# Joining the query stage of a cross-attention, differential-attention and routed-FFN kernel to the program behind it

## The chip, the cores and the metric

The kernel runs on one NeuronCore of a Trainium2 chip. The metric is the device time of one launch in microseconds (us), as the median of the runs. The kernel before takes 2628.18 us (three runs, 2627.98 to 2628.78). A profile of one execution shows when each instruction of each engine ran. The engines are PE (matrix products), DVE (vector), ACT (scalar, used for copies and exponentials), POOL (GpSimd) and SP (which issues the transfers). PEld is the loading of weights into PE.

## The reference, cut to what matters

```python
# x: (64, 32, 512)   ctx: (64, 257, 512)
h = layernorm(x)                       # "first norm": over the last 512 values of each of the 2048 tokens
q = rope(h @ Wq.T)                     # 16 heads of 32, rotated by cos and sin of the position
k = rope(ctx @ Wk.T);  v = ctx @ Wv.T  # 257 context tokens for each of the 64 batches
x = x + softmax(q k^T / sqrt(32)) v @ Wo.T          # cross-attention
x = x + differential_attention(layernorm(x))        # 8 heads of 2 x 128
x = x + routed_and_shared_ffn(layernorm(x))         # two routed experts and a shared one
```

Everything is float32. The change concerns the first norm, the query projection, the keys and values of the 257th context token ("last tokens") and the splitting of the first contexts; what stands behind them is not touched.

## The kernel before, in words

A float32 product is made in three passes of TensorE: each operand is split into a high part (`hi`, a copy by ACT to the rounded type float32r) and a low part (`lo`, the rest, a subtraction by DVE or POOL), and `three_pass` (line 113 of the profile) adds hi x hi, hi x lo and lo x hi over the four slices of 128 of the inner size. A product of 512 columns is thus 12 matmuls.

Tokens are handled in 4 groups (`GROUPS`) of 512, each of 4 tiles (`GT`) of 128 tokens; the 512 features are 4 slices (`KT`).

The program has three blocks one after the other, and every engine ends one before any engine begins the next:

- A first block of SP alone issues the transfers of `ident`, `cos_k` and `sin_k` (lines 2121 to 2123).
- `block_a` is the query stage. SP loads `x` in groups of 1 MB, with `Wq` behind the first group, then `Wk`, the last tokens and two contexts (lines 308 to 317). For each group DVE takes the statistics of the four tiles, ACT the square root, DVE the reciprocal and the normed rows (`Norm.vector_stats`, `Norm.scalar_sd`). PE turns them by transposes into two banks of PSUM, `turned[0]` and `turned[1]`; the third tile waits until the first has been split by ACT and DVE (`scalar_hi`, `vector_lo`). PE turns group g ahead of the four products of group g-1 (`query`), two banks `proj` taking turns. DVE multiplies each product by cos and shuffles its halves (`rope`), POOL multiplies the shuffled copy by sin and adds (lines 342 and 346), and SP stores the queries to HBM. POOL also makes the low parts of the four weights (line 332): `Wq` at the start, and one more after each of the first three groups. Ahead of the last group's four products PE makes the keys and values of the last tokens: 96 matmuls of 64 columns (`last_ps`), waiting for the low parts of `Wk` and `Wv`.
- `block_bcd` is all the rest. It begins with the splits of the first context (ACT line 999, DVE line 1586) and goes on with 32 phases (one for each pair of batches), in which PE projects keys and values (`project`, lines 113), scores, turns and attends; then the other two stages. It has a first-pass form of its norm, `variances` on DVE and `rstd` on POOL (a power of -0.5, line 891), which the query stage does not use.

In each block the order of an engine's work is the order in which it is written, and semaphores are the only waits between engines.

Of the kernel before, what the change touches and what calls it, by code (L numbers as in the profile page):

```python
# [29 lines left out]
P = 128  # L30
# [41 lines left out]
def f32(ap):  # L72

    return ap.bitcast(F32)
# [42 lines left out]
class Norm:  # L117

    CHAIN = 4

    def __init__(self, name, sb, pb, sem, x, ident):
        self.x, self.ident = x, ident
        self.stats = sb(name + "_stats", [P, GT, BN])
        self.mean_sum = sb(name + "_mean_sum", [P, GT])
        self.mean_gap = sb(name + "_mean_gap", [P, GT])
        self.means = [sb(f"{name}_mean{i}", [P, GT]) for i in range(2)]
        self.gap_sq = sb(name + "_gap_sq", [P, GT])  # L130
        self.var_sum = sb(name + "_var_sum", [P, GT])
        self.sd = sb(name + "_sd", [P, GT])
        self.rstds = [sb(f"{name}_rstd{i}", [P, GT]) for i in range(2)]
        self.eps = sb(name + "_eps", [P, 1])
        self.xn = [sb(f"{name}_xn{i}", [P, GT, D]) for i in range(2)]
        self.turned = [pb(f"{name}_turned{i}", [P, KT, P]) for i in range(2)]
        self.chain = sem(name + "_chain")
        self.eps_set = sem(name + "_eps_set")
        self.var_ready = sem(name + "_var_ready")
        self.sd_ready = sem(name + "_sd_ready")  # L140
        self.xn_ready = sem(name + "_xn_ready")
        self.turn_done = sem(name + "_turn_done")
        self.hi_ready = sem(name + "_hi_ready")
        self.lo_ready = sem(name + "_lo_ready")

    def start(self, dve):
        dve.memset(self.eps[:, :], EPS).then_inc(self.eps_set, 1)

    def vector_stats(self, dve, g):
        mean, rstd = self.means[g % 2], self.rstds[g % 2]  # L150
        for s in range(GT):
            ins = dve.bn_stats(self.stats[:, s, :], self.x[:, g * GT + s, :])
        ins.then_inc(self.chain, 1)
        dve.wait_ge(self.chain, g * self.CHAIN + 1)
        dve.tensor_tensor(self.mean_sum[:, :], self.stats[:, :, 1], self.stats[:, :, 4], ALU.add)
        dve.tensor_tensor(self.mean_gap[:, :], self.stats[:, :, 1], self.stats[:, :, 4], ALU.subtract)
        dve.tensor_tensor(self.var_sum[:, :], self.stats[:, :, 2], self.stats[:, :, 5], ALU.add).then_inc(self.chain, 1)
        dve.wait_ge(self.chain, g * self.CHAIN + 2)
        dve.tensor_scalar(mean[:, :], self.mean_sum[:, :], 0.5, None, ALU.mult)
        dve.tensor_tensor(self.gap_sq[:, :], self.mean_gap[:, :], self.mean_gap[:, :], ALU.mult).then_inc(self.chain, 1)  # L160
        dve.wait_ge(self.chain, g * self.CHAIN + 3)
        dve.scalar_tensor_tensor(self.var_sum[:, :], self.gap_sq[:, :], D / 4.0, self.var_sum[:, :], ALU.mult, ALU.add)\
            .then_inc(self.var_ready, 1)
        dve.wait_ge(self.sd_ready, g + 1)
        dve.reciprocal(rstd[:, :], self.sd[:, :]).then_inc(self.chain, 1)
        dve.wait_ge(self.chain, g * self.CHAIN + 4)
        for s in range(GT):
            ins = dve.tensor_scalar(self.xn[g % 2][:, s, :], self.x[:, g * GT + s, :],
                                    mean[:, s:s + 1], rstd[:, s:s + 1], ALU.subtract, ALU.mult)
        ins.then_inc(self.xn_ready, 1)  # L170

    def scalar_sd(self, act, g):
        act.wait_ge(self.var_ready, g + 1)
        act.activation(self.sd[:, :], self.var_sum[:, :], ACT.Sqrt, bias=self.eps[:, :], scale=1.0 / D).then_inc(self.sd_ready, 1)

    def tensor_turn(self, pe, g):
        pe.wait_ge(self.xn_ready, g + 1)
        for s in range(GT):
            if g * GT + s >= 2:
                pe.wait_ge(self.lo_ready, g * GT + s - 1)  # L180
            for k in range(KT):
                mm = pe.transpose(self.turned[s % 2][:, k, :], self.xn[g % 2][:, s, k * P:(k + 1) * P], self.ident[:, :])
            mm.then_inc(self.turn_done, 1)

    def scalar_hi(self, act, g, hi):
        for s in range(GT):
            act.wait_ge(self.turn_done, g * GT + s + 1)
            act.activation(hi(s), self.turned[s % 2][:, :, :], ACT.Copy).then_inc(self.hi_ready, 1)

    def vector_lo(self, dve, g, hi, lo):  # L190
        for s in range(GT):
            dve.wait_ge(self.hi_ready, g * GT + s + 1)
            dve.tensor_tensor(lo(s), self.turned[s % 2][:, :, :], f32(hi(s)), ALU.subtract).then_inc(self.lo_ready, 1)


# [71 lines left out]
def block_a(nc, sb, pb, sem, io, x, ident, cos_k, sin_k, key_last, value_last, weights, const_loaded, ctx_raw, ctx_loaded):  # L267


    names = ("Wq", "Wk", "Wv", "Wo")  # L270
    wq = (sb("wq_hi", [P, KT, D], F32R), sb("wq_lo", [P, KT, D], F32R))
    split = {"Wq": wq, "Wk": weights[0], "Wv": weights[1], "Wo": weights[2]}
    w_raw = [sb(f"w_raw{i}", [P, KT, D]) for i in range(2)]
    norm = Norm("n1", sb, pb, sem, x, ident)
    xt = [(sb(f"xt_hi{i}", [P, KT, GROUP], F32R), sb(f"xt_lo{i}", [P, KT, GROUP], F32R)) for i in range(2)]
    last_raw = sb("last_raw", [P, KT, BATCH])
    last_hi, last_lo = sb("last_hi", [P, KT, BATCH], F32R), sb("last_lo", [P, KT, BATCH], F32R)
    last_sin = sb("last_sin", [P, KT, BATCH])
    cos_part = [sb(f"cos_part{i}", [P, GROUP]) for i in range(2)]
    sin_part = [sb(f"sin_part{i}", [P, GROUP]) for i in range(2)]  # L280
    queries = sb("queries", [P, KT, GROUP])
    proj = [pb(f"proj_a{i}", [P, D]) for i in range(2)]
    last_ps = pb("last_ps", [P, 2, KT, BATCH])

    x_loaded = [sem(f"x_loaded{g}") for g in range(GROUPS)]
    w_loaded = [sem(f"w_loaded_{n}") for n in names]
    w_hi = sem("w_hi")
    w_lo = sem("w_lo")
    last_loaded = sem("last_loaded")
    last_hi_ready = sem("last_hi_ready")  # L290
    last_lo_ready = sem("last_lo_ready")
    q_done = sem("q_done")
    q_halves = sem("q_halves")
    q_sin = sem("q_sin")
    q_ready = sem("q_ready")
    last_done = sem("last_done")
    last_step = sem("last_step")
    last_ready = sem("last_ready")
    q_stored = [sem(f"q_stored{t}") for t in range(KT)]

    with nc.Block() as block:
        @block.sync
        def _(sp):
            x_v = io["x"].rearrange("(t p) d -> p t d", p=P)
            ctx_v = io["ctx_main"].rearrange("(k p) n -> p k n", p=P)

            def load_w(n):
                sp.dma_start(w_raw[n % 2][:, :, :], io[names[n]].rearrange("(k p) n -> p k n", p=P)).then_inc(w_loaded[n], 16)
# [5 lines left out]
            load_w(1)  # L314
            sp.dma_start(last_raw[:, :, :], io["ctx_last"].rearrange("(k p) n -> p k n", p=P)).then_inc(last_loaded, 16)
            for r in range(2):
                sp.dma_start(ctx_raw[r][:, :, :], ctx_v[:, :, r * 2 * TKM:(r + 1) * 2 * TKM]).then_inc(ctx_loaded[r], 16)
            for g in range(GROUPS):
                if g < 2:
                    sp.wait_ge(w_lo, g + 1)  # L320
                    load_w(g + 2)
                for t in range(KT):
                    sp.wait_ge(q_ready, g * KT + t + 1)
                    sp.dma_start(io["queries"][:, t, g * GROUP:(g + 1) * GROUP], queries[:, t, :]).then_inc(q_stored[t], 16)
            for t in range(KT):
                sp.wait_ge(q_stored[t], 16 * GROUPS)

        @block.gpsimd
        def _(gp):
            def split_lo(n):  # L330
                gp.wait_ge(w_hi, n + 1)
                gp.tensor_tensor(split[names[n]][1][:, :, :], w_raw[n % 2][:, :, :], f32(split[names[n]][0][:, :, :]),
                                 ALU.subtract).then_inc(w_lo, 1)
# [1858 lines left out]
```

## Time and profile before

| what | value |
|---|---|
| median of the runs | 2628.18 us |
| the profiled execution's own time | 2631.53 us |
| its span on the core | 2629.4 us |
| PE busy | 2551.5 us, 97% of the span |
| DVE, ACT, POOL busy | 45%, 31%, 31% |
| first product of the query stage begins | 35.76 us after the span's start |
| first product behind the query stage begins | 129.69 us |

The span is the time from the first to the last instruction of the profiled execution; 2.13 us of its own time lie around it. A busy share of the whole span says little about a stage of 130 us, so the stage is read by the order of its instructions and by the granted clock of PE (1.00 is 2.4 GHz, 0.50 is 1.2 GHz).

### The profile page before, as it was taken

Reading aid. Unit: us, or ns where it says so; the run is one execution under the profiler, and the core shown is the slowest. Engines: PE = TensorE matmul, PEld = TensorE weight load, DVE = VectorE, ACT = ScalarE, POOL = GpSimd, SP = SyncE. Lnnn points to the kernel's source line nnn. Section 1 sums busy time; section 2 is a strip of 40 time slices with the busy share of each in tenths; the row PEclk is TensorE's granted clock in tenths of the full one; section 3 lists DMA queues with packets and bytes.
Section 4 is the critical chain, followed back from the end, with each engine's and each line's share of the span. In section 5 each row is a group of like instructions: output and inputs, shape, how many; then the busy total and the mean of one; then the engine's idle time right before and its main releaser. Section 6 shows DMA issues by size and latency. Waiting matters only on the chain.

```text
span 2629.4 us, 50503 instructions
## 1 busy us (share of the span) xinstructions
PE 2551.5 (97%) x21584; PEld 2124.8 (81%) x21584; DVE 1185.8 (45%) x2279; ACT 825.1 (31%) x1829; POOL 825.6 (31%) x566
## 2 busy tenths in 40 slices
PE   3899999999999999999999999999999999999998
PEld 3787888888888887888888888888778888878887
DVE  6355555555555556433333333345533444353233
ACT  2133433433433434333333333333223232331110
POOL 2644334344344343011011011012343333342232
PEclk9899999999999999999999999999999999999999
DMA  5121111111111110131011011001132332331012
GB/s 183 60 75 37 54 36 36 54 36 42 48 36 42 48 38 18 50 121 37 21 49 37 21 49 37 13 19 49 63 130 96 128 128 103 114 144 46 27 33 96
DMA packets 69497, 161.39 MB, mean 61 GB/s; under 512 B 21668, under 2 KB 22180, under 8 KB 62119
## 3 DMA queue, kind: packets, MB, share of 16 engines
q1 hardware_dynamic: 61046, 109.14, 12.6%
q0 software_dynamic: 8320, 50.34, 5.4%
q8 instruction: 104, 1.70, 0.3%
q14 instruction: 27, 0.21, 0.0%
HBM read 140.06 MB, written 24.12 MB: 62 GB/s over the span
## 4 chain that ended last, share of the span: by engine, by line
PE 89%; DVE 3%; ACT 1%; POOL 1%; issue 1%; DMA 0%; DVEq 0%; SPq 0%; ACTq 0%
PE proj L113 66%; PE attention L113 12%; PE attention L1252 2%; PE attention L1241 2%; PE turned L113 2%; PE turned L1265 1%; PE turned L1354 1%; DVE w_lo L224 1%; PE attention L1330 1%; PE attention L1344 1%; ACT w_hi L220 1%; POOL xn_slots_dram L934 1%; DVE relu L248 0%; PE turned L1234 0%; DMA xn<-xn_slots_dram 0%
## 5 line engine op out<-in xcount | busy, mean ns | idle before, releaser
L874 POOL TENSOR_TENSOR sin_b<-sin_b,sin_k 128x512 f32<-128x512 f32 x128 | 198.8, 1553 | 509.1 <-DVE sin_b L1601 509.0
L257 POOL TENSOR_TENSOR hidden_lo<-relu,hidden_hi 128x512 fp32r<-128x512 f32 (+1 forms) x144 | 211.6, 1474 | 404.4 <-ACT hidden_hi L253 404.0
L253 ACT ACTIVATE hidden_hi<-relu 128x512 fp32r<-128x512 f32 (+1 forms) x144 | 87.6, 608 | 538.4 <-DVE relu L248 538.4
L113 PE MATMUL attention<-w_hi,hidden_hi 128*128 128x512 f32 x544 | 215.5, 396 | 6.8 <-DVE w_lo L224 4.2
L994 ACT ACTIVATE values<-proj 128x512 f32<-128x512 f32 x128 | 78.2, 611 | 433.9 <-PE proj L113 433.9
L113 PE MATMUL proj<-ctx_hi,wk_hi 128*128 128x512 f32 x512 | 203.3, 397 | 10.0 <-DVE ctx_lo L1586 9.9
L903 POOL TENSOR_TENSOR c_rms_inv<-c_mean_sq,neg_half 128x4 f32<-128x4 f32 x32 | 44.1, 1377 | 537.9 <-DVE c_mean_sq L1694 537.9
L113 PE MATMUL attention<-w_lo,hidden_hi 128*128 128x512 f32 x544 | 212.4, 390 | 0.0
L113 PE MATMUL attention<-w_hi,hidden_lo 128*128 128x512 f32 x544 | 212.2, 390 | 0.0
L113 PE MATMUL proj<-xt_hi,w_qk_hi 128*128 128x512 f32 x512 | 202.9, 396 | 0.4 <-issue 0.4
L113 PE MATMUL proj<-wv_hi,ctx_hi 128*128 128x512 f32 x512 | 203.0, 396 | 0.0
L113 PE MATMUL proj<-ctx_hi,wk_lo 128*128 128x512 f32 x512 | 200.4, 391 | 0.0
L113 PE MATMUL proj<-ctx_lo,wk_hi 128*128 128x512 f32 x512 | 200.3, 391 | 0.0
L113 PE MATMUL proj<-xt_hi,w_qk_lo 128*128 128x512 f32 x512 | 199.8, 390 | 0.0
L113 PE MATMUL proj<-wv_hi,ctx_lo 128*128 128x512 f32 x512 | 199.5, 390 | 0.0
L113 PE MATMUL proj<-wv_lo,ctx_hi 128*128 128x512 f32 x512 | 199.5, 390 | 0.0
L113 PE MATMUL proj<-xt_lo,w_qk_hi 128*128 128x512 f32 x512 | 199.4, 389 | 0.0
L1052 ACT ACTIVATE qk<-proj 128x512 f32<-128x512 f32 x128 | 76.6, 598 | 356.1 <-PE proj L113 356.1
L867 POOL TENSOR_TENSOR ctx_lo<-ctx_raw,ctx_hi 128x512 fp32r<-128x512 f32 x124 | 169.2, 1391 | 0.0
L1732 DVE SCALAR_TENSOR_TENSOR x_res<-proj,c_rms_inv,x_res 128x512 f32<-128x512 f32 x128 | 95.9, 749 | 149.1 <-PE proj L113 149.1
L1598 DVE TENSOR_TENSOR cos_b<-proj,cos_k 128x512 f32<-128x512 f32 x128 | 88.3, 690 | 157.8 <-PE proj L113 157.8
L1005 ACT ACTIVATE probs<-attention,neg_max 128x256 f32<-128x256 f32 x256 | 118.4, 489 | 125.9 <-DVE last_above L1619 125.9
(270 smaller groups left out, 6010.6 us busy)
## 6 DMA issues: line engine op xcount, KB each, us to landing
ctx_raw<-in_ctx_main_dram SPq DMA_DIRECT2D x32, 1024.0 KB, 5.7
w_qk_raw<-in_w_qk_dram SPq DMA_DIRECT2D x8, 1024.0 KB, 5.3
idle_w<-in_w_dram SPq DMA_DIRECT2D x32, 256.0 KB
w_raw<-in_w_dram SPq DMA_DIRECT2D x8, 1024.0 KB, 4.9
x_res<-in_x_dram SPq DMA_DIRECT2D x4, 1024.0 KB, 12.1
queries_dram<-queries SPq DMA_DIRECT2D x16, 256.0 KB, 2.0
q_pair<-queries_dram SPq DMA_DIRECT2D x32, 128.0 KB, 5.5
w_v_raw<-in_w_v_dram SPq DMA_DIRECT2D x8, 512.0 KB, 4.5
```

Of the source, the lines that this page charges most:

```text
L113: mm = pe.matmul(out, a, b, start=start and n == 0, stop=stop and n == len(passes) - 1)
L253: act.activation(self.split[n % 2][0][:, m, 0:width], self.relu[m % 2][:, 0:width], ACT.Copy).then_inc(self.hi_ready, 1)
L257: gp.tensor_tensor(self.split[n % 2][1][:, m, 0:width], self.relu[m % 2][:, 0:width], f32(self.split[n % 2][0][:, m, 0:width]), ALU.subtract)\
L867: gp.tensor_tensor(ctx_lo[par][:, k, :], ctx_raw[par][:, k, :], f32(ctx_hi[par][:, k, :]), ALU.subtract)\
L874: gp.tensor_tensor(part, part, sin_k[:, 0:TKM].unsqueeze(1).broadcast_to([P, 2, TKM]), ALU.mult)\
L994: act.activation(values[par][:, m, :], proj[m % 2][:, :], ACT.Copy).then_inc(v_ready, 1)
L1005: ins = act.activation(probs[b][:, r, :], scores[:, r, b, :], ACT.Exp, bias=neg_max[:, b, r:r + 1], scale=X_SCALE, accum_out=row_sum[:, b, ...
L1052: act.activation(dst, proj[m % 2][:, :], ACT.Copy).then_inc(c_proj_read, 1)
L1241: mm = pe.matmul(scores[t * TQ:(t + 1) * TQ, r, b, :], q_pair[par][rows, t, b * TQ:(b + 1) * TQ], keys[rows, t, b, :], start=True, stop=Tr ...
L1252: mm = pe.transpose(turned[:, n, r, c, :], probs[b][:, 2 * half + r, c * P:(c + 1) * P], ident[:, :])
L1598: dve.tensor_tensor(cos_part[t % 2][:, :].rearrange("p (b k) -> p b k", k=TKM), proj[t % 2][:, :].rearrange("p (b k) -> p b k", k=TKM), co ...
L1732: dve.scalar_tensor_tensor(x[:, g * GT + s, :], proj[s % 2][:, :], c_rms_inv[:, s:s + 1], x[:, g * GT + s, :], ALU.mult, ALU.add).then_inc ...
```

## The change

`block_a`, `Norm` and the block of constants go; their work becomes the head of what was `block_bcd`, now `program`, in one block, with buffers laid over ones that are used later.

- **Loads.** The first group of `x` is loaded in four tiles, each with a semaphore; the first is the first transfer of the program, then `ident`, the other three, `Wq`, `cos_k`, `sin_k`, and the rest. A context and `Wv` follow when the low part of `Wq` is made, the second context behind the first stored queries.
- **First norm.** DVE takes each tile's statistics as it lands (`a_stats`), then `a_variances`; POOL makes the reciprocal root (`a_rstd`, in place of ACT's root and DVE's reciprocal); DVE makes the normed rows (`a_normed`).
- **Turned rows in four banks.** `a_turn` has a bank for each tile (`ln_place(1, s)`) and waits only for the split of the same tile of the group before.
- **Order.** PE: products 0, 1, 2 of group g, the turning of group g+1, product 3 of group g. DVE puts statistics, variances, normed rows and low parts of group g+1 around the four `rope` of group g. POOL makes `a_rstd(g + 1)` behind the first query sum of group g, and a weight's low part at the end of groups 0, 1 and 3.
- **Last tokens.** The 96 small matmuls are cut into 48 for the keys ahead of the last group and 48 for the values behind it.
- **First contexts.** ACT and DVE split the first context before the last group's `rope`.

```diff
-            for g in range(GROUPS):
-                sp.dma_start(x[:, g * GT:(g + 1) * GT, :], x_v[:, g * GT:(g + 1) * GT, :]).then_inc(x_loaded[g], 16)
-                if g == 0:
-                    load_w(0)
+            for s in range(GT):
+                sp.dma_start(x[:, s, :], x_v[:, s, :]).then_inc(tile_loaded[s], 16)
+                if s == 0:
+                    sp.dma_start(ident[:, :], io["ident"]).then_inc(const_loaded, 16)
+            load_w(0)
...
+            gp.wait_ge(neg_half_set, 1)
+            a_rstd(0)
+            w_split_lo(0)
+            gp.wait_ge(const_loaded, 16 * CONSTS)
+            for g in range(GROUPS):
+                q_sum(g, 0)
+                if g + 1 < GROUPS:
+                    a_rstd(g + 1)
+                for t in range(1, KT):
+                    q_sum(g, t)
+                if g < 2:
+                    w_split_lo(g + 1)
+                if g == 1:
...
+                    gp.tensor_tensor(last_lo[:, :, :], last_raw[:, :, :], f32(last_hi[:, :, :]), ALU.subtract).then_inc(last_lo_ready, 1)
+            w_split_lo(3)
...
+            w_split_hi(0)
+            a_hi(0)
+            a_hi(1)
+            w_split_hi(1)
...
+            def a_turn(g):
+                pe.wait_ge(ln_xn_ready, g + 1)
+                for s in range(GT):
+                    if g:
+                        pe.wait_ge(ln_lo_ready, GT * (g - 1) + s + 1)
+                    for k in range(KT):
+                        mm = pe.transpose(ln_place(1, s)[:, k, :], a_xn[g % 2][:, s, k * P:(k + 1) * P], ident[:, :])
+                    mm.then_inc(ln_turn_done, 1)
...
-            norm.tensor_turn(pe, 0)
-            for g in range(1, GROUPS):
-                norm.tensor_turn(pe, g)
-                if g == 1:
-                    pe.wait_ge(w_lo, 1)
-                query(g - 1)
+            a_turn(0)
+            for g in range(GROUPS - 1):
+                query(g, (0, 1, 2))
+                a_turn(g + 1)
+                query(g, (3,))
+            last_tokens(0)
+            query(GROUPS - 1, range(KT))
+            last_tokens(1)
...
+            a_stats(0)
+            a_variances(0)
+            a_normed(0)
+            a_lo(0)
+            dve.wait_ge(const_loaded, 16 * CONSTS)
+            for g in range(GROUPS - 1):
+                a_stats(g + 1)
+                rope(g, 0)
+                a_variances(g + 1)
+                rope(g, 1)
+                a_normed(g + 1)
+                rope(g, 2)
+                a_lo(g + 1)
+                rope(g, 3)
+            for k in range(KT):
+                dve.wait_ge(ctx_hi_ready, k + 1)
+                dve.tensor_tensor(ctx_lo[0][:, k, :], ctx_raw[0][:, k, :], f32(ctx_hi[0][:, k, :]), ALU.subtract)\
+                    .then_inc(ctx_lo_ready, 1)
...
+            for t in range(KT):
+                rope(GROUPS - 1, t)
```

The products, transposes, sums and stores are the same in number and size as before. The other lines of the diff only raise the counts for which the later norms wait.

## Rows read from the trace of the kernel before

**Rows 1.** The page's first part: busy time of each engine, share, instructions.

```profile
PE 2551.5 (97%) x21584; PEld 2124.8 (81%) x21584; DVE 1185.8 (45%) x2279; ACT 825.1 (31%) x1829; POOL 825.6 (31%) x566
```

**Rows 2.** Stretches: length, busy by engine, then PE's granted clock, DMA share, GB/s.

```profile
49.70:61.00 11.30, 0.00 (x0) 0.00 (x0) 10.80 (x18) 1.27 (x3) 7.52 (x4) 0.66 0.34 106
89.94:94.30 4.36, 4.36 (x41) 4.36 (x40) 1.35 (x3) 0.00 (x0) 4.28 (x4) 1.00 0.22 87
94.30:111.40 17.10, 17.10 (x70) 16.03 (x70) 1.60 (x5) 0.00 (x0) 5.80 (x3) 0.50 0.06 24
119.90:129.70 9.80, 0.01 (x1) 0.01 (x1) 3.88 (x9) 3.22 (x7) 3.85 (x4) 0.77 0.32 98
129.70:135.30 5.60, 5.60 (x13) 4.44 (x14) 0.25 (x5) 1.04 (x3) 0.00 (x0) 0.50 0.86 238
129.70:2629.40 2499.70, 2472.50 (x21232) 2057.47 (x21232) 1122.64 (x2143) 803.17 (x1798) 765.69 (x525) 1.00 0.18 58
```

**Rows 3.** Timeline up to the first product: start, duration, engine, line, operation.

```profile
0.73 0.39 SPq L2121 DMA_DIRECT2D ident<-in_ident_dram  x1
...
2.47 0.39 SPq L311 DMA_DIRECT2D x_res<-in_x_dram  x1
...
2.91 0.50 SPq L308 DMA_DIRECT2D w_raw<-in_Wq_dram  x1
...
9.21 2.47 DVE L152 BATCH_NORM_STATS2 n_stats<-x_res 128x6 f32<-128x512 f32 x4 [6.60 <-DMA x_res<-in_x_dram]
...
12.57 1.28 ACT L174 ACT_TABLE_LOAD   x1 [12.57 <-DVE n_var_sum L162]
...
14.07 1.89 ACT L359 ACTIVATE wq_hi<-w_raw 128x2048 fp32r<-128x2048 f32 x1
...
16.05 4.65 POOL L332 TENSOR_TENSOR wq_lo<-w_raw,wq_hi 128x2048 fp32r<-128x2048 f32 x1 [15.60 <-ACT wq_hi L359]
...
35.76 0.77 PE L113 MATMUL proj_a<-xt_hi,wq_hi 128*128 128x512 f32 x1
```

**Rows 4.** Transfers: issuer, count, KB each, us from issue to landing.

```profile
w_raw<-in_Wq_dram SPq DMA_DIRECT2D x1, 1024.0 KB, 8.8
```

**Rows 5.** Timeline of PE: second and third product begin, eight transposes.

```profile
40.46 0.39 PE L113 MATMUL proj_a<-xt_hi,wq_hi 128*128 128x512 f32 x1
...
43.18 0.39 PE L113 MATMUL proj_a<-xt_hi,wq_hi 128*128 128x512 f32 x1
...
48.62 1.03 PE L182 MATMUL n_turned<-ident,n_xn 128*128 128x128 f32 x8
```

**Rows 6.** Timeline of POOL: one query's sum, two low parts.

```profile
42.16 1.29 POOL L342 TENSOR_TENSOR sin_part<-sin_part,sin_k 128x512 f32<-128x512 f32 x1 [21.46 <-DVE sin_part L415]
43.53 1.30 POOL L346 TENSOR_TENSOR queries<-cos_part,sin_part 128x512 f32<-128x512 f32 x1
...
52.88 4.50 POOL L332 TENSOR_TENSOR wk_lo<-w_raw,wk_hi 128x2048 fp32r<-128x2048 f32 x1
...
84.57 0.75 POOL L352 TENSOR_TENSOR last_lo<-last_raw,last_hi 128x256 fp32r<-128x256 f32 x1
```

**Rows 7.** Timeline of DVE from 48 to 64 us.

```profile
48.89 0.69 DVE L413 TENSOR_TENSOR cos_part<-proj_a,cos_k 128x512 f32<-128x512 f32 x1 [1.37 <-PE proj_a L113]
...
49.51 0.73 DVE L415 STREAM_SHUFFLE sin_part<-proj_a 128x512 f32<-128x512 f32 x1
...
52.94 4.46 DVE L157 TENSOR_TENSOR n_var_sum<-n_stats 128x4 f32<-128x4 f32 x1
...
58.44 1.91 DVE L168 TENSOR_SCALAR n_xn<-x_res,n_mean,n_rstd 128x512 f32<-128x512 f32 x4
```

**Rows 8.** The later norms: instructions that write `ln_rstd` (min/median/max ns), then POOL and DVE at 1833 us.

```profile
L891 POOL TENSOR_TENSOR ln_rstd<-ln_var,neg_half x6: 1002/1006/2310, 1000.2 to 1847.2; 128x4 f32<-128x4 f32 x5, 128x12 f32<-128x12 f32 x1
...
1833.56 1.16 POOL L903 TENSOR_TENSOR c_rms_inv<-c_mean_sq,neg_half 128x4 f32<-128x4 f32 x1
...
1833.69 1.91 DVE L1792 TENSOR_SCALAR xn<-x_res,ln_mean,ln_rstd 128x512 f32<-128x512 f32 x4
```

More of the change, by code:

```diff
@@ L114, in three_pass @@
     return mm
[L117 to L193, printed above, removed]
@@ L564, in block_bcd @@
     c_scores = attention[:, :, 2 * DH:2 * DH + 2 * TQ].rearrange("p j (i k) -> p i j k", k=TQ)
+    tile_loaded = [sem(f"tile_loaded{s}") for s in range(GT)]
+    x_loaded = [sem(f"x_loaded{g}") for g in range(GROUPS)]
+    a_w_loaded = [sem(f"w_loaded_{n}") for n in names]
+    a_w_hi = sem("w_hi")
+    a_w_lo = sem("w_lo")
+    neg_half_set = sem("neg_half_set")
+    last_loaded = sem("last_loaded")
+    last_hi_ready = sem("last_hi_ready")
+    last_lo_ready = sem("last_lo_ready")
+    last_done = sem("last_done")
+    last_step = sem("last_step")
+    q_done = sem("q_done")
+    q_halves = sem("q_halves")
+    q_sin = sem("q_sin")
+    q_ready = sem("q_ready")
+    q_stored = [sem(f"q_stored{t}") for t in range(KT)]
     q_loaded = [sem(f"q_loaded{i}") for i in range(2)]
@@ L1032, in phase @@
                 value_out(r, 1, par)
+                if first and par == 0:
+                    for t in range(KT):
+                        act.wait_ge(q_stored[t], 16 * GROUPS)
                 exps(r, 0)
@@ new lines, in a_variances, with a_normed @@
+            def a_variances(g):
+                variances(g, slice(g * GT, (g + 1) * GT))
+            def a_normed(g):
+                dve.wait_ge(ln_rstd_ready, g + 1)
+                if g >= 2:
+                    dve.wait_ge(ln_turn_done, GT * (g - 1))
+                for s in range(GT):
+                    t = g * GT + s
+                    ins = dve.tensor_scalar(a_xn[g % 2][:, s, :], x[:, t, :], ln_mean[:, t:t + 1], ln_rstd[:, t:t + 1],
+                                            ALU.subtract, ALU.mult)
+                ins.then_inc(ln_xn_ready, 1)
@@ new lines, in a_lo, with rope @@
+            def a_lo(g):
+                for s in range(GT):
+                    dve.wait_ge(ln_hi_ready, g * GT + s + 1)
+                    dve.tensor_tensor(a_xt[g % 2][1][:, :, s * P:(s + 1) * P], ln_place(1, s),
+                                      f32(a_xt[g % 2][0][:, :, s * P:(s + 1) * P]), ALU.subtract).then_inc(ln_lo_ready, 1)
+            def rope(g, t):
+                n = g * KT + t
+                if n >= 2:
+                    dve.wait_ge(q_ready, n - 1)
+                dve.wait_ge(q_done, n + 1)
+                dve.tensor_tensor(cos_part[t % 2][:, :].rearrange("p (b q) -> p b q", q=TQ),
+                                  proj[t % 2][:, :].rearrange("p (b q) -> p b q", q=TQ), cos_q, ALU.mult)
+                dve.stream_shuffle(sin_part[t % 2][:, :], proj[t % 2][:, :], SHUFFLE_HALVES).then_inc(q_halves, 1)
@@ L1840, in _ @@
             phases(dve, phase)
-            variances(0, EARLY)
+            variances(GROUPS, EARLY)
             lam_sum(1)
@@ L1869, in _ @@
             add_output(PAIRS // 2 - 1)
-            variances(1, LATE)
+            variances(GROUPS + 1, LATE)
             normed(2)
```

318 lines of the change are left out of this document (132 added, 186 removed).

## The prediction, made before the changed kernel ran

> **What bounds the kernel now.** I read the page's first part, then the stretches, then the timeline of the first 130 us engine by engine. PE is busy for 97% of the span [rows 1], so time can only be won where PE waits or runs at the lower of its two clocks (1.2 against 2.4 GHz). Behind 129.70 us it is busy for 2472.5 of 2499.7 us [rows 2], and the change leaves that part's work alone. What is left is the query stage. Its PE work at the full clock is small: a product takes 2.72 us (from 40.46 to 43.18), a group's 16 transposes 2.06 us (eight in 1.03) [rows 5], the 96 small matmuls 10.2 us (41 in 4.36) [rows 2]. That makes 16 x 2.72 + 4 x 2.06 + 10.2 = 62 us of the 129.7. The other 68 us are waits and lower clock: the first product begins only at 35.76 [rows 3]; PE idles for 11.3 us from 49.70, where DVE's statistics were held for 4.46 us by a sum that began just after POOL's low part of Wk and ended with it [rows 2, 6, 7]; it idles again for the 9.8 us between the blocks [rows 2]. After both of these idles the clock stood at 0.50. It also fell during the small matmuls and stayed at 0.50 from 94.30 to 111.40 [rows 2].
>
> The sum is made against the profiled span of 2629.4 us. Its execution took 2631.53 us, 0.13% above the median of 2628.18; I take the saving off the median. About 0.2% (5.3 us) is what a measurement of this kernel can tell from no change.
>
> **The start.** Two chains lead to the first product. For Wq: before, it was issued at 2.91 and took 8.8 us to land, so 11.7 [rows 3, 4]. Now x is the first transfer, at 0.73 instead of 2.47 [rows 3], and the two tables come behind Wq. Wq is still issued at about 2.9 (sixth in the queue), so the least gain is nothing; I take the 1.8 us by which its predecessors move, hence 9.9, and as the other bound twice that, 8.1. Then ACT's table load 1.28, hi 1.89, POOL's lo 4.65 [rows 3]: 17.8. For the norm: x at 9.21 less 1.74 is 7.5; last tile's statistics 0.7 (a quarter of 2.47, and its start), seven small steps about 1.0 (my estimate, at 0.15 each), the power 1.0 [rows 8], normed rows 1.91 [rows 7], sixteen transposes at the lower clock 4.1, the last tile's hi and lo 1.3 (estimate: a DVE pass over 512 columns is 0.69 [rows 7], ACT's a quarter of 1.89 and its start): 17.5. The first product begins at 17.85 against 35.76, bounds 17.5 and 19.6 (Wq landing as before). The four banks remove the wait of the third tile for the first; ACT's root leaves the chain and POOL's power enters it, at about the same price.
>
> **Group 0.** The first product is still at the lower clock, 4.7 us (35.76 to 40.46) [rows 3, 5], then two at 2.72: 22.55, 25.3, 28.0. The turning of group 1 waits for its normed rows, and these wait for POOL: DVE's rope ends 1.35 us after the first product (0.69 and 0.73, overlapping) [rows 7], at 23.95; POOL's query sum takes 2.67 from 24.1 (42.16 to 44.83) [rows 6], to 26.75. DVE's variances collide with it. Their operands lie in SBUF like those of the sum that POOL held for 4.46 us [rows 7]; a few may slip in between two POOL instructions, so they end between 25 and 27.2. I take 27.2, the nearest row being the held one. Then rope(0, 1) to 28.55, normed rows to 30.5, transposes to 32.55, product 3 to 35.3. PE idles for 2.5 us, too short beside the idles of the rows for me to charge a fall of the clock; if it falls, 2 to 3 us more.
>
> **Groups 1 and 2.** This is the new bound. POOL's low part of Wk, then of Wv, stands between the last sum of one group and the first of the next, and the next norm's power stands behind that. Counted from the end E of product 3: rope 1.4, sum 2.8 with its start (E + 4.2), low part 4.55 (E + 8.75) [rows 6], next first sum 2.7 (E + 11.45), end of the variances 0.45, rope 1.35, normed rows 1.91: transposes begin at E + 15.2. PE has three products until then, 8.2 us, and idles for 7.0. Without the collision, power (1.0) and normed rows follow the sum directly and it is E + 14.4. After 7 us of idle I charge the lower clock: 4.1 for the transposes and 1.5 more of the 5.6 us that PE spent at 0.50 after the 9.8 us idle [rows 2], so product 3 takes 3.4. One round is 15.2 + 4.1 + 3.4 = 22.7: 58.0, and with last_lo (0.75 [rows 6]) 81.5. Were the clock kept, each round would be 2.7 shorter. The low parts of groups 0 and 1 were ready when wanted, so nothing else is late: ACT's high parts, the stores and the transfers have 10 us or more to spare in this walk.
>
> **Last group.** 48 small matmuls 5.1 us (86.6), four products 10.9 (97.5), 48 more 5.1: the first key product begins at 102.6 instead of 129.7. POOL's low part of Wo ends at 97.5 + 4.2 + 4.6 = 106.3; the first sine of the keys is wanted at 102.6 + 2.7 + 1.4 = 106.7, so it is hidden, by 0.4 us; each us without that cover would be a us of POOL, of which the two banks absorb the first few. The splits of the first context and the barrier, which made the 9.8 us, lie behind products now: ACT makes the high parts after group 3's rows, DVE's four low parts (0.69 each [rows 7], up to twice that against POOL's sums) run during the small matmuls and product 0.
>
> **Clock in the small matmuls.** Before, it fell after 4.36 us of them [rows 2]. Each half lasts 5.1, so it may fall in either. In the first, 0.7 us and about 2.6 of the next product are lost (12 matmuls at 0.50 until 111.40 [rows 2]): 3.3. In the second, 0.7; and the key products start at the lower clock as they do now. If it does not fall there, the 2.8 us lost from 129.70 to 135.30 come back. Both fall: 27.1 - 3.3 - 0.7 = 23.1 saved; one: 26.4 or 26.6; none: 29.9. I take one. Saved: 26.5 us, so 2601.7.
>
> **A rule against the change.** Row: at 1833 us DVE's four normed rows began while a POOL instruction was under way and took 1.91 us, as they do alone [rows 7, 8]. The Trainium skill, "SBUF — State Buffer", section "Who interferes with whom", counts tensor_scalar among the operations that can take the port pair shared with GpSimd, so that the second to issue blocks until the first ends. By that the normed rows would be held by the query sum beside them; the row does not agree, since DVE was not longer. The sum stands by the row.
>
> **Rivals.**
> *Normed rows held by POOL* (0.08). In each of three rounds two POOL instructions of 1.3 us [rows 6] may stand in the way of four rows: up to 2.6 x 3 = 7.8 more, 2609.5. For it: the sum held for 4.46 us; against it: the rows at 1833 us. (The rule above would make it so.)
> *Clock kept through the 7 us idles* (0.12). Two rounds at 2.7 less: 2596.3. Against it: both longer idles ended at 0.50 [rows 2]; nothing between 2.5 and 9.8 us was seen.
> *The earlier start is not there* (0.12). The tiles or Wq land no sooner and Wq's low part ends at 20.7 as now (16.05 + 4.65): 2.9 less, 2604.6.
> *PE never leaves the lower clock* (0.02), the case on the other side. With an idle in each round, PE might stay at 0.50 until the key products. Then 17.85 + 3 x 5.44 + 4.1 + 5.44 = 43.7; two rounds of 15.2 + 9.5 and 0.75 make 93.9; 10.2 + 21.8 + 10.2 more is 136.1, 6.4 us later than now: 2634.6. It decides only if the clock stays down for nearly all of the stage. Against it: it rose after every cold start before.
> *Forecast* (0.66): 2601.7, itself from 2598 to 2606.
>
> **How the numbers follow.** The likeliest case gives 2601.7. The range 2595 to 2610 takes in the kept clock, no fall in the small matmuls (2598.3), both falls (2605.1), the late start and the held rows; left out are combinations of several. Faster by over 0.2% needs 5.3 us, and all cases but one save at least 18: 0.96 faster, 0.02 within, 0.02 slower.
>
> **What would show it.** Right: the first product near 18; PE idle for some 7 us ahead of the turnings of groups 2 and 3 with POOL at a weight's low part in the middle of it, and less ahead of group 1's; no idle ahead of the key products, which begin near 103 to 106; about 2500 us from there to the end. Wrong: an idle of PE that ends with a transfer; normed rows of more than 1.9 us; a first sine of the keys that waits for Wo's low part; a longer remainder.

## The result, and the profile after

The changed kernel takes 2610.52 us in its first four runs (2606.22, 2608.01, 2613.03, 2613.49), against 2628.48 for the kernel before in the same session (four runs, 2627.98 to 2629.61). The ratio is 0.993, with a 95% interval of 0.9913 to 0.9947. That is 18.0 us saved where 26.5 were forecast, and half a microsecond above the range. Five more runs of the same kernel (k1_again below) have a median of 2608.83; the median of all nine is 2608.8, which lies inside the range, so that the first four lie above it is in part chance. The profiled execution is the fastest of the nine: 2606.22 us, with a span of 2604.3.

The page's first part, which answers to [rows 1]:

```profile
PE 2542.1 (98%) x21584; PEld 2117.5 (81%) x21584; DVE 1201.1 (46%) x2278; ACT 823.5 (32%) x1824; POOL 830.8 (32%) x570
```

PE has the same 21584 matmuls and is busy for 9.4 us less, so it ran them at the lower clock for less time. The other 15.7 us of the span are waits that are gone.

The stretches of the changed kernel, in the columns of [rows 2] (busy times in the order PE, PEld, DVE, ACT, POOL): the remainder from the first key product on, rounds 0, 1 and 2 (each to the end of its product 3), the three parts of the last group, and then four stretches at the lower clock.

```profile
107.44:2604.30 2496.86, 2469.84 (x21233) 2054.91 (x21232) 1123.33 (x2145) 800.83 (x1794) 768.78 (x526) 1.00 0.17 59
17.02:35.50 18.48, 14.51 (x65) 12.24 (x66) 15.45 (x28) 4.40 (x6) 8.97 (x7) 0.91 0.65 243
35.50:58.90 23.40, 14.85 (x66) 12.48 (x65) 20.49 (x31) 4.21 (x6) 15.99 (x10) 0.78 0.27 90
58.90:82.70 23.80, 14.77 (x67) 12.44 (x65) 20.97 (x31) 4.71 (x9) 16.67 (x11) 0.78 0.25 89
82.70:88.85 6.15, 6.15 (x50) 6.15 (x49) 5.88 (x7) 1.55 (x1) 3.21 (x2) 0.84 0.07 29
88.85:102.17 13.32, 13.32 (x52) 10.81 (x51) 5.34 (x13) 0.00 (x0) 6.36 (x5) 0.82 0.10 37
102.17:107.44 5.27, 5.27 (x49) 5.27 (x49) 1.36 (x3) 2.19 (x4) 5.05 (x5) 0.99 0.25 94
...
28.90:32.30 3.40, 2.86 (x14) 2.87 (x15) 2.65 (x7) 1.20 (x3) 1.51 (x2) 0.50 0.20 77
...
46.00:56.20 10.20, 3.94 (x18) 3.84 (x19) 9.23 (x16) 2.02 (x4) 7.21 (x6) 0.50 0.13 51
...
86.90:93.70 6.80, 6.80 (x22) 5.74 (x22) 3.06 (x6) 0.00 (x0) 0.64 (x1) 0.50 0.10 39
107.44:110.80 3.36, 3.36 (x10) 2.59 (x10) 0.67 (x6) 0.00 (x0) 3.36 (x1) 0.50 0.31 91
```

In rounds 1 and 2 PE mostly waits for one turning: it is busy for 14.8 of 23.4 and 23.8 us, and the clock stands at 0.50 for 10.2 us of each (46.00 to 56.20 above, 69.90 to 80.10 in the next).

The chain of waits shows what a round waits for. Columns: start, duration, what; `attention` from L1284 are the transposes, `turned` the small matmuls.

```profile
12.19 2.81 PE attention L1284 x12
...
17.02 3.02 PE proj L113 x12
...
26.03 3.36 DVE xn L1752 x3
...
29.44 3.33 PE attention L1284 x16
32.77 2.77 PE proj L113 x12
...
52.27 3.67 PE attention L1284 x16
55.94 2.93 PE proj L113 x12
...
76.07 3.68 PE attention L1284 x16
79.74 2.96 PE proj L113 x12
82.70 6.15 PE turned L113 x48
```

Timeline of DVE: the normed rows of groups 0, 1 and 2, and the first step of the variances of round 1. A bracket tells how long the engine was idle before, and what ended that.

```profile
10.13 1.92 DVE L1752 TENSOR_SCALAR xn<-x_res,ln_mean,ln_rstd 128x512 f32<-128x512 f32 x4 [1.24 <-POOL ln_rstd L697]
...
25.57 3.81 DVE L1752 TENSOR_SCALAR xn<-x_res,ln_mean,ln_rstd 128x512 f32<-128x512 f32 x4
...
40.48 3.82 DVE L1658 TENSOR_TENSOR ln_mean_sum<-ln_stats 128x4 f32<-128x4 f32 x1
...
48.41 3.79 DVE L1752 TENSOR_SCALAR xn<-x_res,ln_mean,ln_rstd 128x512 f32<-128x512 f32 x4
```

Timeline of POOL over the same time.

```profile
25.75 1.48 POOL L710 TENSOR_TENSOR sin_b<-sin_b,sin_k 128x512 f32<-128x512 f32 x1 [0.22 <-DVE sin_b L1769]
27.32 1.32 POOL L714 TENSOR_TENSOR queries<-cos_b,sin_b 128x512 f32<-128x512 f32 x1
...
39.69 4.59 POOL L701 TENSOR_TENSOR wk_lo<-w_raw,wk_hi 128x2048 fp32r<-128x2048 f32 x1
...
48.60 1.47 POOL L710 TENSOR_TENSOR sin_b<-sin_b,sin_k 128x512 f32<-128x512 f32 x1 [0.23 <-DVE sin_b L1769]
50.14 1.32 POOL L714 TENSOR_TENSOR queries<-cos_b,sin_b 128x512 f32<-128x512 f32 x1
```

The rows of group 0 begin when POOL is idle and take 1.92 us, as in [rows 7, 8]. Those of groups 1 and 2 have a query's two POOL instructions beside them and take 3.8; so do those of group 3 (3.79, from 72.22). The single instructions of the 16 rows (count, then shortest, median and longest in ns) show that it is not an even slowing:

```profile
L1752 DVE TENSOR_SCALAR xn<-x_res,ln_mean,ln_rstd x16: 534/542/1486, 10.1 to 75.5; 128x512 f32<-128x512 f32 x16
```

In each of the three rounds two of the four rows take 1.48 us and the other two 0.54: each of the two POOL instructions cost one row 0.94 us. The variances of round 1 stand still until POOL's low part of Wk is done, which the forecast had. The sign that the prediction named as one against it, rows of more than 1.9 us, is there in all three rounds. The key products begin at 107.44, behind the 103 to 106 that it named as a sign for it.

### The profile page after: what moved, and what is told of

Same layout as the page of the kernel before. It is cut to its first block, busy times and chain, and to the rows that moved or that the text cites. A ratio compares the mean times of both kernels' runs of the same rounds, so it can differ in the third digit from the quotient of the medians.

```text
span 2604.3 us, 50488 instructions
## 1 busy us (share of the span) xinstructions
PE 2542.1 (98%) x21584; PEld 2117.5 (81%) x21584; DVE 1201.1 (46%) x2278; ACT 823.5 (32%) x1824; POOL 830.8 (32%) x570
## 4 chain that ended last, share of the span: by engine, by line
PE 92%; DVE 5%; ACT 1%; POOL 1%; issue 1%; DMA 1%; SPq 0%; DVEq 0%; ACTq 0%; POOLq 0%
PE proj L113 67%; PE attention L113 13%; PE attention L1117 2%; PE turned L113 2%; PE attention L1106 2%; PE turned L1130 2%; PE turned L1219 1%; DVE w_lo L145 1%; PE attention L1195 1%; PE attention L1209 1%; ACT w_hi L141 1%; POOL xn_slots_dram L773 1%; PE attention L1284 1%; DVE xn L1752 0%; DVE relu L169 0%
```

## The experiments

All medians below stand against the kernel before on the same chip; its medians there were 2628.62, 2628.44 and 2629.22 us, so the sessions agree within 0.8 us. In a first session ran k1 to k4, in a second k5 to k8, in a third k9 to k11. The changed kernel itself ran beside k2 to k4 only (k1), so what is said of k5 to k11 against it (2608.8) compares two sessions.

**The changed kernel once more (k1_again),** with no edit.

> The changed kernel unchanged, once more. Its four executions lay 7 us apart (2606.2 to 2613.5), those of the kernel before 1.6 us. Theory: the differences are in TensorE's clock; the changed stage has five short idles or stretches of small matmuls, and how many of them end at 0.50 differs from execution to execution. Then this profile shows falls at other places than the profiled execution before it, the time goes with the number of microseconds at 0.50 (half of them are lost), and the stretch behind the first key product is 2497 to 2500 us. Rival: a transfer (x, Wq or the stores of queries) lands later in some executions; then an idle of PE ends with a transfer and the granted clock is the same. Expected 2606 to 2614.

2608.83 us (2606.9 to 2609.24), ratio 0.9921 (0.9908 to 0.9935). Its profiled span is 2607.3, 3.0 us longer than the one above. From the chain of waits:

```profile
17.18 4.88 PE proj L113 x12
```

The first product ran at the lower clock here, as the forecast had it (4.7), where the profiled execution above found PE already up (3.02). The turning of group 1 begins 2.0 us later (31.46), the key products 2.5 (109.94). A fall of the clock that the execution above lacks is there too, at 1901.9 us for 3.4 us. The other falls are the same in number and length, and up to the key products no idle of PE ends with a transfer in either.

**POOL's low parts moved behind the next norm's power (k2_pool_late).**

```diff
                 if g + 1 < GROUPS:
                     a_rstd(g + 1)
-                for t in range(1, KT):
-                    q_sum(g, t)
-                if g < 2:
-                    w_split_lo(g + 1)
-                if g == 1:
+                if g in (1, 2):
+                    w_split_lo(g)
+                if g == 2:
...
+                for t in range(1, KT):
+                    q_sum(g, t)
```

> POOL makes the low parts of Wk and Wv behind the power of the next norm, in groups 1 and 2, in place of ahead of the next group's first query sum. Theory (the round is set by POOL): from product 3 to the next turning it is rope 1.4, query sum 2.8, first sum of the next group 2.7, rest of the variances 0.45, rope 1.35, normed rows 3.8 (held) = 12.5 in place of 16.7, so each of two rounds is about 4.2 us shorter, first key product near 99, time some 8 us less. Rival (DVE's own work or the clock sets the round): the same work stands in DVE's queue, the round stays above 22 us and the time within 2 us of the changed kernel.

2608.59 us (2607.76 to 2614.01), ratio 0.9927 (0.9913 to 0.994): no gain. The low part is out of the way of the variances, whose last step now ends at 46.86, 8.0 us behind product 3 where it was 11.7. But DVE's rows issue right behind the same power, and the low part takes them instead. Timeline of DVE, then of POOL:

```profile
46.69 0.17 DVE L1668 TENSOR_SCALAR ln_var<-ln_var_all 128x4 f32<-128x4 f32 x1
...
48.00 7.96 DVE L1752 TENSOR_SCALAR xn<-x_res,ln_mean,ln_rstd 128x512 f32<-128x512 f32 x4
```

```profile
47.93 4.50 POOL L701 TENSOR_TENSOR wk_lo<-w_raw,wk_hi 128x2048 fp32r<-128x2048 f32 x1
52.38 1.45 POOL L710 TENSOR_TENSOR sin_b<-sin_b,sin_k 128x512 f32<-128x512 f32 x1
```

Single rows, as above:

```profile
L1752 DVE TENSOR_SCALAR xn<-x_res,ln_mean,ln_rstd x16: 532/1212/4705, 11.2 to 78.6; 128x512 f32<-128x512 f32 x16
```

The rows last 6.05 us longer than alone: one row is held by the low part for 4.2 us, and two by the sum behind it for 0.94 each. My expectation had counted the order of POOL's work and left out that the rows stand in it.

**POOL waits for the rows ahead of the second sum (k3_pool_waits).**

```diff
                     a_rstd(g + 1)
+                    gp.wait_ge(ln_xn_ready, g + 2)
                 for t in range(1, KT):
```

> POOL waits for a group's normed rows before it begins the second query sum. Theory (the four normed rows are held by POOL's sum beside them, 3.8 us in place of 1.9): the rows take 1.92 us again, each of three turnings begins 1.9 us earlier, POOL has 2 us and more of idle later in the round to make up for it, and the time is 4 to 6 us less than the changed kernel's. Rival (the rows are slow for another reason, or POOL's delay comes back through the rings): rows stay at 3.8 us, or the ropes wait for POOL, and the time is the same or longer.

2604.89 us (2602.68 to 2605.86), ratio 0.991 (0.9895 to 0.9925), 3.9 us less than the changed kernel beside it, with no run of either inside the other's spread. The rows take 1.91 us again; the turnings begin at 30.07, 49.64 and 72.52, although in this execution the first product began later (17.86) and at the lower clock (4.70).

**The first group of x in one transfer (k4_one_load),** and `ident` ahead of it. DVE waits for that one transfer where it waited for each tile.

```diff
-            for s in range(GT):
-                sp.dma_start(x[:, s, :], x_v[:, s, :]).then_inc(tile_loaded[s], 16)
-                if s == 0:
-                    sp.dma_start(ident[:, :], io["ident"]).then_inc(const_loaded, 16)
+            sp.dma_start(ident[:, :], io["ident"]).then_inc(const_loaded, 16)
+            sp.dma_start(x[:, 0:GT, :], x_v[:, 0:GT, :]).then_inc(tile_loaded[0], 16)
             load_w(0)
```

> The first group of x in one transfer, behind ident, in place of four tiles. Theory (the first product waits for the norm, which begins with the tile that lands last): statistics of all four tiles follow the landing, 2.5 us in place of 0.7, and the first product begins about 2 us later, near 19; the time is 2 us longer. Rival (Wq's chain sets the first product): Wq's low part ends near 17 as now and the first product is within 0.5 us of 17.0.

2613.0 us (2611.16 to 2616.56), ratio 0.9942 (0.9929 to 0.9956): 4.2 us more than the changed kernel, where I expected 2. The power begins at 10.38 instead of 9.04, 1.3 us later, and ACT's high part of Wq 1.0 us earlier (9.32 for 10.34). So POOL's low part of Wq begins just ahead of the rows and holds them. Timelines of DVE and POOL:

```profile
11.46 6.09 DVE L1750 TENSOR_SCALAR xn<-x_res,ln_mean,ln_rstd 128x512 f32<-128x512 f32 x4 [1.24 <-POOL ln_rstd L695]
```

```profile
11.42 4.48 POOL L699 TENSOR_TENSOR wq_lo<-w_raw,wq_hi 128x2048 fp32r<-128x2048 f32 x1
```

So the first product begins at 22.76, 5.7 us later than at the top. In the changed kernel the rows begin 2.2 us ahead of the low part (10.13 and 12.33) and are done before it. In group 0 of k2, where the low part began 0.3 us before the rows were done, they still took 1.91 us.

**Both edits of POOL's order (k5_late_waits):** k2, with the wait of k3 ahead of the low part.

> POOL makes the next norm's power, waits for its normed rows, and only then makes the low part of Wk (group 1) or Wv (group 2) and the other sums. Theory (what the move of the low parts won was taken back by the normed rows, which the low part held for 8.0 us): rows take 1.92 us, the first round's turning begins 11 us behind product 3 in place of 16.7, PE idles for 3 us in place of 8.5; POOL's sums now come late in group 2, so the second round wins less. First key product 99 to 103, time 2598 to 2602. Rival (the rows are not what holds the round): time as that of the kernel in which the low parts alone are moved, 2608.

2595.5 us (2592.95 to 2596.97), ratio 0.9871 (0.9856 to 0.9886): 13 us less than the changed kernel and 2.5 below what I expected. The turning of group 3 begins at 65.30 instead of 76.07. Alone k2 gave nothing and k3 gave 4; together they free the variances and the rows.

**The 96 small matmuls in one piece (k6_uncut).**

```diff
             last_tokens(0)
-            query(GROUPS - 1, range(KT))
             last_tokens(1)
+            query(GROUPS - 1, range(KT))
```

> All 96 small matmuls of the last tokens ahead of the last group's products, as in the kernel before; all else as changed. Theory (a long stretch of small matmuls lowers the clock once and keeps it low): 48 more matmuls at 0.50 cost 5 us, the fall behind the second half goes, so the first key product is at full clock (3 us back at most) but waits for the last products' read: 2 to 5 us longer than the changed kernel, about 2612. Rival (the cut is worth nothing, since each half ends at a fall too): within 1 us of the changed kernel.

2614.84 us (2613.22 to 2617.8), ratio 0.9947 (0.9934 to 0.9961), 6 us more, a little over what I expected. The stretches of k6, in the columns as above:

```profile
86.92:91.50 4.58, 4.58 (x43) 4.58 (x41) 4.32 (x6) 1.60 (x1) 2.81 (x2) 0.99 0.00 0
91.50:108.60 17.10, 17.10 (x69) 15.94 (x69) 2.84 (x6) 0.00 (x0) 0.41 (x1) 0.50 0.04 15
```

The clock falls 4.58 us into them and stays down for 17.1 us, as it did before the change [rows 2]. Cut in two it was down for 6.8. From the first small matmul to the first key product it is 31.4 us, where the changed kernel has 24.7. Half of the difference of 10.3 at the lower clock is 5.1, and 1.5 us more is an idle of PE ahead of the first key product at 118.30, which waits for DVE's last shuffle.

**Two banks for the turned rows (k7_two_banks).** The third tile waits for the split of the first, as before the change.

```diff
-                    if g:
-                        pe.wait_ge(ln_lo_ready, GT * (g - 1) + s + 1)
+                    if g * GT + s >= 2:
+                        pe.wait_ge(ln_lo_ready, g * GT + s - 1)
...
-                        mm = pe.transpose(ln_place(1, s)[:, k, :], a_xn
+                        mm = pe.transpose(ln_place(1, s % 2)[:, k, :], a_xn[g % 2][:, s, k * P:(k + 1) * P], ident[:, :])
...
```

> Turned rows in two banks, each third tile waiting for the split of the first; all else as changed. Theory (turning at the lower clock is nearly as slow as the splits, so the wait is short): each of four turnings 0.5 to 1 us longer, time 1 to 3 us longer, 2610 to 2612. Rival (the banks carry the gain of the stage): 2 us and more a turning, 8 us or more in all.

2613.84 us (2612.15 to 2616.47), ratio 0.9943 (0.993 to 0.9957), 5 us more, which is more than I expected. Timeline of PE, one turning:

```profile
59.50 1.97 PE L1284 MATMUL attention<-ident,xn 128*128 128x128 f32 x8 [8.54 <-DVE xn L1752]
62.03 1.97 PE L1284 MATMUL attention<-ident,xn 128*128 128x128 f32 x8 [0.56 <-DVE x_lo L1759]
```

The turning lasts 4.5 us instead of 3.7. Four times 0.8 explain 3.3 of the 5; the rest is open.

**PE's idles filled (k8_filled).** This adds matmuls whose result nothing reads.

```diff
                 query(g, (0, 1, 2))
+                if g:
+                    for i in range(24):
+                        pe.matmul(out_bank, a_w[0][0][:, i % KT, 0:P], a_xt[g % 2][0][:, i % KT, :], start=True, stop=True)
                 a_turn(g + 1)
```

> As the changed kernel, with 24 matmuls of 512 columns that nobody reads put into PE's idles ahead of the turnings of groups 2 and 3 (added work, 5.4 us in idles of 8.5). Theory (the clock that falls in these idles costs time behind them): no fall there, the transposes take 2.1 us in place of 3.7 and product 3 2.7 in place of 2.9, 1.8 us in each of two rounds, time 3 to 4 us shorter, about 2605. Rival (the clock in the turnings is hidden by ACT's and DVE's splits behind them, which set when the next products begin): no difference.

2607.86 us (2606.42 to 2609.01), ratio 0.9922 (0.9908 to 0.9935), 1.0 us less than k1, which their spreads don't tell from nothing, where I expected 3 to 4. Timeline of PE, round 1:

```profile
43.28 5.60 PE L1314 MATMUL turned<-x_hi,wq_hi 128*128 128x512 f32 x24
52.11 3.28 PE L1284 MATMUL attention<-ident,xn 128*128 128x128 f32 x16 [3.23 <-DVE xn L1755]
```

The clock still fell, at 52.8 for 3.4 us instead of 46.0 for 10.2, and 3.23 us of idle were left ahead of the turning. The turning took 3.28 instead of 3.67. So the theory was not put to the test in full. In the changed kernel PE is busy for 3.9 of the 10.2 us at the lower clock; the rest lies in the idle and costs nothing. What a turning at the full clock would give is seen in k3, where the first took 1.97.

**k5 with the small matmuls in lots of 24 (k9_mixed).**

```diff
-            last_tokens(0)
-            query(GROUPS - 1, range(KT))
-            last_tokens(1)
+            for i in range(2):
+                for j in range(2):
+                    query(GROUPS - 1, (2 * i + j,))
+                    last_tokens(i, (2 * j, 2 * j + 1))
```

DVE's `key_last` moves behind the second `rope` of the last group.

> The kernel in which POOL's low parts stand behind the normed rows (2595.5), and the small matmuls dealt out in lots of 24 between the last group's four products; key_last is made behind the second rope. Theory (each block of 48 small matmuls ends with a fall of the clock, which costs the next product and the first key product): no fall from the last turning to the key products, the last group's eight pieces take 21.2 us in place of 25.4, time 2 to 5 us less, 2591 to 2594. Rival (the clock falls for another reason, or the stage behind absorbs it): same time within 1 us.

2590.17 us (2588.28 to 2592.51), ratio 0.9852 (0.9838 to 0.9865). It is the best version, 39 us below the kernel before, and a little below what I expected. The chain of waits in the last group:

```profile
67.23 6.61 PE proj L113 x24
73.85 2.60 PE turned L113 x24
76.45 2.83 PE proj L113 x12
79.27 2.60 PE turned L113 x24
```

Each lot takes 2.60 us, which is the full clock, and PE doesn't idle until the keys at 92.73. The granted clock from 67.23 to there is 0.95; all of the loss is at its start, from the turning (1.00 from 70.00 on).

**The low parts of the first context behind the last rope (k10_split_late).**

```diff
-            for k in range(KT):
...
...
             for t in range(KT):
                 rope(GROUPS - 1, t)
+            for k in range(KT):
+                dve.wait_ge(ctx_hi_ready, k + 1)
+                dve.tensor_tensor(ctx_lo[0][:, k, :], ctx_raw[0][:, k, :], f32(ctx_hi[0][:, k, :]), ALU.subtract)\
+                    .then_inc(ctx_lo_ready, 1)
```

> As the changed kernel, but DVE makes the low parts of the first context behind the last rope in place of ahead of it. Theory (the second block of small matmuls covers 5.3 us, and DVE needs 1.4 and then 2.7 to 4.6 us): the first key product waits at most 1 us, time within 1 us of the changed kernel; the early split as such is worth nothing once the barrier is gone. Rival (the split on the path was what the 9.8 us idle held): 3 us and more longer.

2615.1 us (2613.0 to 2618.45), ratio 0.9949 (0.9935 to 0.9963): 6 us more than the changed kernel, where I expected one at most. Timeline of DVE, then the chain:

```profile
103.53 8.93 DVE L1797 TENSOR_TENSOR ctx_lo<-ctx_raw,ctx_hi 128x512 fp32r<-128x512 f32 x4
```

```profile
102.17 5.28 PE turned L113 x48
107.45 5.11 issue
112.56 12.62 PE proj L113 x44
```

Before the change the four took 2.51 us (127.14 to 129.65), with POOL idle. Here POOL's last sum and then its low part of Wo (4.94 us from 106.98) stand in their way, and PE waits for 5.11 us. The clock stands at 0.50 in that idle and for 5.1 us of the key products, where it was 3.4. In the changed kernel they are held too (4.63 us from 84.06), but while PE has the small matmuls.

**The rows ahead of the second rope (k11_rows_first).** DVE's order alone, no wait.

```diff
                 a_variances(g + 1)
-                rope(g, 1)
                 a_normed(g + 1)
+                rope(g, 1)
                 rope(g, 2)
```

> As the changed kernel, but DVE makes the normed rows ahead of rope(g, 1) in place of behind it; POOL then has no sum to make while they run, without any new wait. Theory (the rows are held only by a POOL sum that runs beside them): rows 1.92 us, turnings 1.9 us earlier, time 4 us less than the changed kernel, 2604 to 2606, as with the wait on POOL. Rival (the wait on POOL won something else, the rows being slow in themselves): no gain.

2604.23 us (2602.53 to 2605.04), ratio 0.9905 (0.989 to 0.9921): the gain of k3 by another way; its slowest run is below the fastest of the changed kernel's nine. POOL's second sum has no shuffled copy to work on until the rows are done. Timelines of DVE and POOL:

```profile
27.55 1.91 DVE L1752 TENSOR_SCALAR xn<-x_res,ln_mean,ln_rstd 128x512 f32<-128x512 f32 x4 [1.14 <-POOL ln_rstd L697]
```

```profile
26.50 1.02 POOL L697 TENSOR_TENSOR ln_rstd<-ln_var,neg_half 128x4 f32<-128x4 f32 x1 [0.30 <-DVE ln_var L1668]
30.81 1.29 POOL L710 TENSOR_TENSOR sin_b<-sin_b,sin_k 128x512 f32<-128x512 f32 x1 [3.29 <-DVE sin_b L1769]
```

## Why the prediction was wrong, and where it held

The direction and the mechanism came out: POOL's chain is the bound of a round, the barrier's wait is gone, and the clock falls in the first half of the small matmuls. Term by term, in the profiled execution:

| term | forecast | measured |
| --- | --- | --- |
| first product begins | 17.85 | 17.02 |
| product 3 of group 0 ends | 35.3 | 35.54 |
| from there to the turning, group 1 | 15.2 | 16.73 |
| the same, group 2 (with `last_lo`) | 15.95 | 17.20 |
| turning and product 3 | 7.5 | 6.60, 6.64 |
| last group, forecast with one fall | 24.4 | 24.74 |
| remainder, forecast with one fall | 2496.9 | 2496.86 |

**The step that failed** is "normed rows 1.91", and the choice behind it: "The sum stands by the row". The row at 1833 us had beside it a POOL instruction of 1.16 us on 128x4 values, issued first. What stands beside the rows in the query stage is two instructions on 128x512 values. They were not comparable, and I let the unlike row overrule the rule. Beside a sum the rows take 3.8 us, beside a low part 6.09 (k4), beside a low part and a sum 7.96 (k2), and alone 1.91 (k3, k11). So the rival of 0.08 is what happened. Its price was 7.8 at most; the rows show 1.9 three times, 5.7, and undoing it gave back 3.9 us (k3) and 4.6 (k11 against the median of the nine runs). That the hold is POOL's is shown by two different edits, one of POOL's order and one of DVE's. In the profiled execution much of the 5.7 is hidden: the first product begins 0.8 us earlier and is 1.7 shorter than in the sum, and in rounds 1 and 2 the turning with product 3 is 0.9 shorter. That its saving comes near the sum is therefore in part luck. The clause of the Trainium skill, "SBUF — State Buffer", section "Who interferes with whom", that the prediction set aside agrees with these rows. So does what the same section says of a DVE instruction with two inputs in SBUF against a GpSimd instruction that reads SBUF: k10's low parts took 8.93 us. By its words the row at 1833 should have been held as well; why it was not stays open.

**The second step** is "I take the saving off the median". By the two profiled executions the kernel saved 25.3 us (2631.53 less 2606.22), close to the 26.5 of the sum; by the nine-run median it saved 19.7. The profiled execution of before lay 3.35 us above its median, and the one of after is 2.6 us below its own. One piece of each is in the traces: before has a stretch of 3.40 us at a clock of 0.52 from 1924.10 that the profiled execution of after lacks, and k1's first product is 1.9 us longer than the one above. Neither belongs to a version: seven of the thirteen traces have such a stretch, k1 among them, and the work around it (from the 36 `attention` matmuls at 1851.86 us to the 24 at 1929.89 in the changed kernel) takes 79.2 to 79.5 us there and 77.8 to 78.0 in the other six. With the rows free, k11 saved 25.0 by medians. So held rows are most of what is missing between 26.5 and 19.7, and the first four runs have two at 2613 besides. There is no trace of those two, and what they lost stays open. A third thing that changes between executions is the landing of x: in k2 and k6, whose edits leave the start alone, the fourth tile's statistics end at 8.92 and 9.38 us for 7.87, and the first product begins at 18.29 and 18.76 for 17.02. The profiled execution of the changed kernel had the cheap side of all three, some 4 to 5 us together; that the two at 2613 had the dear side is not shown. Nine runs of the changed kernel spread over 7.3 us, where the runs of the kernel before in the three sessions spread over 2.6, 3.0 and 5.1.

**The start** was earlier than its lower bound, by 0.5 us. ACT's table load, charged with 1.28 us, ran at 0.73 us, long before Wq landed; before the change it ran at 12.57 behind DVE's sum [rows 3]. The statistics ended 0.3 us earlier than in the sum, and the turning took 3.41 us for 4.1.

**Group 0** was right only by compensation. Its idle is 3.97 us rather than 2.5, and the clock did fall (0.50 from 28.90), so the turning took 3.33 and not 2.06. The first product was at the full clock instead and gave 1.7 back.

**The rounds.** Up to the variances the walk held within 0.5 us: the sum ended at E + 4.2, the low part at E + 8.7, the first sum of the next group at E + 11.3. The lower clock cost 1.8 us a round (6.6 for 2.06 and 2.72) and not the 2.7 charged. A turning took 3.67 for 4.1, and product 3 was slower by 0.2 and not by 0.7. The rival that keeps the clock is refuted by 10.2 us at 0.50 in each of two rounds, and the one on the other side by the products between them (1.00 from 39.30 to 42.70).

**The last group** had its fall in the first half as in the likeliest case, priced 3.3 and measured 3.45 (1.05 in the small matmuls, 2.4 in the products). But the clock fell in the second half as well, at 107.4, just as it ended: the second half takes 5.27 for 5.1, and the key products begin at 0.50, for 3.36 us instead of 5.6. By the prediction's own cases that is "both fall", 23.1 saved and not 26.5; its price of 3.5 for the second fall (0.7 and 2.8) was too high, for it cost about 1.7, half of the 3.36. So the 2.84 us by which the remainder is shorter meet the 2.8 of the sum by luck: the sum had them for no second fall. About 1.1 comes from the shorter stretch at 0.50, and 1.2 from the stretch at 1924 us, which this execution lacks (78.03 us around it for 79.25 before); the last 0.5 is open.

**Hidden work.** The low part of Wo ended at 110.84 and the first sine of the keys began at 113.39, so it was covered by 2.55 us (0.4 in the walk). The early split of the first context, which the walk had in its 27.1 us without a price of its own, is worth some 6 us in this order (k10). The four banks are worth some 5 (k7), where the walk had only said that a wait goes.

## What to carry to other kernels

Where DVE's work that sets the pace can run beside POOL's, give it POOL's idle time, by order or by a wait: moving four rows one place up was worth 4 us, and so was a wait of POOL (k11 and k3, which their spreads don't tell apart). Moving POOL's long instruction away from one victim gave nothing until the next one was out of its way as well (k2 and k5). A row that is to overrule a known hold must have the same size of instruction on the other engine. And take a saving off a median only when both ends of it are medians: one profiled execution was 3.35 us off here, more than most terms of the sum.

## What the runs showed of the hardware

- Normed rows (tensor_scalar, float32, SBUF to SBUF, 128x512) take 1.91 us for four alone, 3.8 beside two POOL instructions of 128x512, 6.09 beside one of 128x2048 (k4), and 7.96 beside one of 128x2048 with two of 128x512 behind it (k2). It is single rows that are held, 0.94 us by a short POOL instruction (1.48 for 0.54) and 4.2 by a long one (4.70). The short POOL instruction that began 0.2 us behind the first row took 1.48 us for 1.28.
- A DVE sum of 128x4 operands takes 0.15 to 0.17 us alone, and 3.82 when it began 0.8 us behind POOL's low part: it ended with it.
- In matmuls of 64 columns, back to back, the clock went from 1.00 to 0.50 after 4.58 us although PE was busy throughout (k6). With 24 of them at a time between products of 512 columns, each lot took 2.60 us and the clock stayed at 1.00 (k9, 70.00 to 92.73).
- The granted clock stood at 0.50 for 10.2 us in each round of the changed kernel, and PE was busy for 3.9 of them; with 3.4 us in place of the 10.2 the time was the same within the spread of the runs (2607.86 and 2608.83, k8 and k1).
